# Group statistics joined by sums and TensorE, six denominator blocks taken in float32, and extra channels summed in two goes

**Profiler page.** The page is one execution under the profiler, slowest core; times in us unless marked ns, Lnnn a source line. Parts: engine busy times, 40 slices in busy tenths (PEclk is TensorE's granted clock), DMA queues, the critical chain, the costliest instruction groups (busy, mean ns, idle before and its releaser), DMA issues.

```text
span 966.8 us, 23997 instructions; the slowest of 8 cores (964.2 to 966.8 us)
## 1 busy us (share of the span) xinstructions
PE 838.3 (87%) x9914; PEld 822.7 (85%) x9914; DVE 842.7 (87%) x1149; ACT 729.5 (75%) x1247; POOL 708.5 (73%) x379
## 2 busy tenths in 40 slices
PE   0000399999999999999999889999999999999997
PEld 0000289999999999999999679999999999999996
DVE  4788967999999999999999958888888888888888
ACT  0000079888888888888886369899999999999984
POOL 0000179689999999999898465488888888888884
PEclk9999999999999999999999999999999999999999
DMA  9999502244445555200000002444444444222223
GB/s 276 342 337 336 170 2 91 68 166 166 160 166 180 181 181 180 91 2 2 1 2 2 1 1 91 181 168 182 171 180 171 179 173 179 86 88 89 82 90 159
DMA packets 9899, 129.84 MB, mean 134 GB/s; under 512 B 1216, under 2 KB 1472, under 8 KB 2240
## 3 DMA queue, kind: packets, MB, share of 16 engines
q1 hardware_dynamic: 9792, 128.31, 37.1%
HBM read 74.24 MB, written 54.07 MB: 133 GB/s over the span
## 4 chain that ended last, share of the span: by engine, by line
PE 77%; DVE 10%; DMA 10%; ACT 1%; issue 1%; SPq 1%; ACTq 0%; DVEq 0%
PE t_ps L610 22%; PE num_ps L685 21%; PE s_ps L646 18%; PE den_ps L666 15%; DMA tile<-x_dram 6%; DMA band_c<-bands_c_dram 4%; DVE stats L722 3%; DVE den_ps L798 2%; DVE shared L807 2%; DVE shared L814 1%; DVE mid L851 1%; PE num_ps L556 1%; ACT shared L506 1%; SPq L300 1%; DVE lane_mv L730 0%
## 5 line engine op out<-in xcount | busy, mean ns | idle before, releaser
L383 POOL TENSOR_TENSOR low<-mid 128x1024 bf16<-128x1024 f32 (+3 forms) x131 | 243.2, 1857 | 76.7 <-DVE mid L851 76.7
L685 PE MATMUL num_ps<-band_c,sT 128*128 128x120 f32 (+1 forms) x2048 | 252.7, 277 | 1.0 <-DVE tile L830 1.0
L610 PE MATMUL t_ps<-band_w,square 128*128 128x130 f32 (+1 forms) x2048 | 252.1, 276 | 1.7 <-DVE mid L851 1.6
L610 PEld LDWEIGHTS t_ps<-band_w,square 128*128 128x128 f32 (+1 forms) x2048 | 238.8, 187 | 2.8 <-DVE mid L851 1.8
L685 PEld LDWEIGHTS num_ps<-band_c,sT 128*128 128x128 f32 (+1 forms) x2048 | 239.0, 192 | 1.2 <-issue 1.2
L457 ACT ACTIVATE top<-t_ps,rvar_col 128x512 bf16<-128x512 f32 (+1 forms) x256 | 172.9, 688 | 44.9 <-PE t_ps L610 31.0
L722 DVE BATCH_NORM_STATS2 stats<-tile 128x6 f32<-128x384 f32 (+3 forms) x357 | 166.6, 522 | 25.9 <-DMA tile<-x_dram 25.9
L798 DVE SCALAR_TENSOR_TENSOR den_ps<-den_ps,shared 128x960 f32<-128x960 f32 (+1 forms) x129 | 143.1, 1109 | 49.7 <-ACT shared L512 49.4
L376 POOL TENSOR_TENSOR tile<-tile,shared 128x960 f32<-128x960 f32 x64 | 142.8, 2231 | 46.7 <-DVE shared L814 46.7
L851 DVE SCALAR_TENSOR_TENSOR mid<-t_ps,rvar_col,top 128x1024 f32<-128x1024 f32 (+3 forms) x131 | 164.0, 1254 | 11.1 <-ACT top L457 10.9
L506 ACT ACTIVATE shared<-den_ps 128x480 f32<-128x480 f32 (+1 forms) x254 | 131.6, 551 | 54.6 <-DVE den_ps L836 54.3
(11 more groups left out here) (71 smaller groups left out, 1222.3 us busy)
## 6 DMA issues: line engine op xcount, KB each, us to landing
tile<-x_dram SPq DMA_DIRECT2D x24, 2112.0 KB, 27.3
out_dram<-tile SPq DMA_DIRECT2D x15, 2112.0 KB, 7.1
first_layer_out<-tile SPq DMA_DIRECT2D x9, 2112.0 KB, 15.4
tile<-first_layer_out SPq DMA_DIRECT2D x9, 2112.0 KB, 9.3
tile<-x_dram SPq DMA_DIRECT2D x2, 1056.0 KB, 37.5
out_dram<-tile SPq DMA_DIRECT2D x3, 528.0 KB, 2.6
out_dram<-tile SPq DMA_DIRECT2D x2, 264.0 KB, 2.1
band_w<-bands_w_dram SPq DMA_DIRECT2D x1, 512.0 KB, 38.2
```

The lines of the kernel that those rows point to most:

```text
L383: nc.gpsimd.tensor_tensor(low[q % 2][0:n, bank], mid[q % 2][0:n, bank], top_half(mid[q % 2][0:n, :])[:, bank], ALU.subtract).then_inc(low_ ...
L610: last = nc.tensor.matmul(t_ps[0:n, into:into + WN], square[visit % 2][:, e * BSEG + (2 * b + r) * HALVES + j, 0:n], band_w[:, 1, j, at:at ...
L685: last = nc.tensor.matmul(num_ps[:, b * BANK + s * m:b * BANK + (s + 1) * m], sT[q % 2][0:n, pixels], band_c[0:n, at:at + m], start=(s == ...
```

**Starting point.**

- three runs: 968.46, 968.82, 969.37 us, median 968.82 us
- profiled execution: 968.74 us; span of the slowest core 966.8 us, of all cores 964.2 to 966.8 us
- busy, share of the span: PE 87%, DVE 87%, ACT 75%, POOL 73%
- block 0's den starts: 129.91 us
- layer 1's first den starts: 569.06 us
- granted clock of TensorE, mean by core: 0.996 to 0.997

**Computes.**

```python
def box_sum(x, axis, w):      # sliding sum of width w, zero padded
    ...
def conv_ref(x):              # WINDOW = (1, 5, 20)
    s = box_sum(x, 2, 5)
    num = box_sum(s * s, 3, 20)
    d = box_sum(box_sum(x * x, 2, 5), 3, 20)
    norm = c0[:, None] * c1[None, :]     # elements in each window
    return nan_to_num(num / (d * norm[None, :, :, None]), nan=1.0)

def gn(v, G=32, eps=1e-5):    # over H, W and 12 channels of a group
    m, s = mean(g, axis=(1, 2, 4)), var(g, axis=(1, 2, 4))
    return (g - m) / sqrt(s + eps)

x = x + conv_ref(gn(x))
x = x + conv_ref(gn(x))
```

**Patch.**

- **Constants.** Their loads go ahead of tile 6's instead of behind the last tile, and VectorE makes the bf16 copies of the bands during the opening.
- **Statistics.** bn_aggr (by group, over all columns so far, in two steps) goes away. bn_stats leaves triples (count, mean, count times variance). Now means are summed as they are (tensor_reduce) and by TensorE with constant weights; for the variance the squared deviations from an early mean ("shift") are summed, and TensorE sums them over partitions with the channels on the output's partitions, so that rstd comes out by channel and nothing is transposed but the mean. A last matmul takes off the shift's square. The early part (12 tiles) is joined while the rest comes in; in layer 0 at blocks 52 to 57, instead of one bn_aggr in each of the blocks 52 to 61.
- **Seams.** In the last tile of layer 0 the statistics of tile 15 are taken earlier, and 3 of 10 groups of the last tile's first part before block 63's arithmetic; block 63 goes by halves through Ln, Exp, the refinement, the weighing and the addition, as block 127 does.
- **PLAIN.** Blocks 0, 1, 62, 63, 64 and 127 don't cut t in parts: ScalarE writes t in float32 and den is made by 8 float32 matmuls instead of 24 bf16 ones.
- **Extra channels.** Sums over the first 240 and the last 16 image rows are made separately, in num's banks: raw sums before the statistics are ready, copied to SBUF by ScalarE; squares of the last 16 rows before block 0's t, the others behind block 0's den. VectorE mixes the large part behind block 0's refinement, and block 0's num waits for that. TensorE's order around a layer's first block is t, den, then t of the next.

```diff
-EARLY = [11, 12]
-WARM_UP = [10, 1]
+EARLY = 12
+REDUCE_AT = 52
+WARM_UP = 5
+PLAIN = [0, 1, 62, 63, 64, 127]
...
 @@ sync: constants ahead of tile SLOTS - 1 instead of behind the last tile
+                    if t == SLOTS - 1:
+                        sp.dma_start(identity[:], ...).then_inc(consts_landed, 16)
...
 @@ scalar
+                def keep_mean(layer):
+                    act.wait_ge(mean_given, layer + 1)
+                    nc.scalar.activation(mean_row[:].rearrange("p (k c) -> p k c", c=CG),
+                                         mean_ps.unsqueeze(2).to_broadcast([P, GROUPS, CG]), ACT.Copy
+                                         ).then_inc(mean_ready, 1)
...
-                        nc.scalar.activation(top[q % 2][0:n, bank], t_ps[0:n, bank], ACT.Copy, scale=rvar_col[0:n, :]
+                        into = mid if q in PLAIN else top
+                        nc.scalar.activation(into[q % 2][0:n, bank], t_ps[0:n, bank], ACT.Copy, scale=rvar_col[0:n, :]
...
                     squares(start)
+                    act.wait_ge(params_ready, 3 * layer + 1)
+                    take_t(start)
                     if layer == 0:
...
+                        square_extra(old)
                     squares(start + 1)
+                    act.wait_ge(params_ready, 3 * layer + 3)
+                    take_s(start)
+                    logs(start)
+                    powers(start)
...
 @@ tensor
+                def sum_wide(source, weights, ends, layer):
+                    n, last_one = IN[layer], layer == 1
+                    last = nc.tensor.matmul(var_ps[0:n, 0:1], source[:, 0:n], weights[:, 0:1], start=ends == "first",
+                                            stop=(ends == "last" and last_one), skip_group_check=True)
...
+                    sum_wide(tiles_wide, weight_tile, "first", layer)
+                    for i in range(2):
+                        sum_wide(part_wide[0][:, i, :], weights[0], "", layer)
+                    if layer == 1:
+                        warm_up(WARM_UP)
+                    pe.wait_ge(tile_measured, TILES * (layer + 1))
+                    for i in range(2):
+                        last = nc.tensor.matmul(mean_ps, weights[1][:], triples[:, :, columns[2 + i], 1], start=False,
+                                                stop=i == 1, skip_group_check=True)
+                    last.then_inc(mean_given, 1)
...
+                            if q in PLAIN:
+                                parts, band = (mid[q % 2][0:n, pixels],), band_c
+                            else:
+                                parts = (top[q % 2][0:n, pixels], top_half(mid[q % 2][0:n, pixels]),
+                                         low[q % 2][0:n, pixels])
+                                band = band_b
...
                     if q == 0:
-                        pe.wait_ge(extra_taken, 3)
...
+                        pe.wait_ge(extra_mixed, 2)
...
                     squares_summed(start)
+                    den_summed(start)
                     if layer == 0:
-                        extra_sums()
+                        pe.wait_ge(extra_squared, 2)
+                        pe.wait_ge(extra_mixed, 1)
+                        extra_matmuls(1, extra_sq, old, extra_summed)
...
 @@ vector
+                def join_tiles(layer):
+                    sum_triples(mean_sum[1], 1, REST)
+                    sum_triples(inner_sum[1], 2, REST)
+                    link(deviate_from_shift(late_dev, REST))
+                    link(nc.vector.tensor_tensor(late_dev[:], late_dev[:], late_dev[:], ALU.mult))
+                    link(nc.vector.tensor_reduce(outer_sum[1][:], late_dev[:], mybir.AxisListType.X, ALU.add))
...
                 def finish(layer):
-                    for k in range(GROUPS - layer):
-                        last = nc.vector.bn_aggr(lane_mv[:, k, :], stats[:, k, 6 * EARLY[layer] - 3:6 * COLUMNS])
...
+                    join_part(layer, 1).then_inc(last_deviated, 1)
+                    dve.wait_ge(mean_ready, layer + 1)
+                    link(nc.vector.tensor_tensor(shift[:], mean_ps, shift[:], ALU.subtract))
...
                 def cut_mid(q):
+                    if q in PLAIN:
+                        return
...
+                        if q in FIRST:
+                            approach(q)
+                            refine(q)
+                        if q == 0:
+                            dve.wait_ge(extra_summed, 2)
+                            mix_extra(slice(0, ROWS - TILE_ROWS))
...
+                        if q == NBLOCK - 1:
+                            dve.wait_ge(tile_measured, 2 * TILES - 1)
+                            join_tiles(1)
+                            dve.wait_ge(rows_out, end - BLOCKS + part_start[1])
+                            measure_part(0, 0, range(PART_SOON))
...
                     if layer == 0:
+                        last = measure_part(0, 0, range(PART_SOON, OUT[0] // CG))
+                        link(last)
+                        join_part(1, 0).then_inc(tiles_joined, 1)
+                        dve.wait_ge(rows_out, after(end - 1))
+                        measure_part(0, 1, range(OUT[0] // CG)).then_inc(tile_measured, 1)
```

More of the change, by code:

```diff
@@ L42 @@
 LAST_PARTS = [3, 1]
+PART_SOON = 3
 HALVED = 1
@@ L154, in similarity_layers_kernel @@
         dve_chain = sem("dve_chain")
-        sums_asked = sem("sums_asked")
-        sums_given = sem("sums_given")
+        early_summed = sem("early_summed")
+        early_mean = sem("early_mean")
+        early_deviated = sem("early_deviated")
+        early_squared = sem("early_squared")
+        tiles_joined = sem("tiles_joined")
+        last_deviated = sem("last_deviated")
+        shift_squared = sem("shift_squared")
+        mean_given = sem("mean_given")
+        mean_turned = sem("mean_turned")
+        variance_given = sem("variance_given")
         log_given = sem("log_given")
@@ L192, in place, with cuts_until, after @@
             return q // NBLOCK, tiles[tile_of(visit) % SLOTS][:, e * BSEG:(e + 1) * BSEG, :]
-        FIRST, ENDS, LAST = [0, NBLOCK], [0, NBLOCK, 2 * NBLOCK - 1], [2 * NBLOCK - 1]
+        FIRST, LAST = [0, NBLOCK], [NBLOCK - 1, 2 * NBLOCK - 1]
+        def cuts_until(q):
+            return sum(p not in PLAIN for p in range(q + 1))
+        def after(q):
+            return counted(q, LAST)
         def counted(q, halved):
@@ L372, in add_ratio @@
                 def add_ratio(q):
[L373 to L376, removed]
+                    for part in pieces(q, LAST):
+                        segs = slice(part.start * PSEG, part.stop * PSEG)
+                        rows = place(q)[1][:, segs, 0:OUT[0]]
+                        ratio = out_view(recip[q % RECIPS], 0).rearrange("p (s c) -> p s c", c=OUT[0])
+                        pool.wait_ge(weighed, counted_half(q, LAST, part.stop - 1))
+                        nc.gpsimd.tensor_tensor(rows, rows, ratio[:, segs, :], ALU.subtract).then_inc(rows_out, 1)
                 def cut_low(q):
+                    if q in PLAIN:
+                        return
                     n = IN[q // NBLOCK]
[L380 to L385, removed]
+                    pool.wait_ge(mid_cut, cuts_until(q))
+                    nc.gpsimd.tensor_tensor(low[q % 2][0:n, :], mid[q % 2][0:n, :], top_half(mid[q % 2][0:n, :]),
+                                            ALU.subtract).then_inc(low_cut, 1)
                 for layer in range(LAYERS):
@@ L581, in turn_means, with early_sums @@
-                def turn_means(layer):
-                    pe.wait_ge(mean_ready, layer + 1)
-                    nc.tensor.transpose(mean_turn_ps, mean_row[:, 0:P], identity[:]).then_inc(means_turned, 1)
-                def turn_deviations(layer):
-                    pe.wait_ge(sums_asked, 3 * layer + 3)
-                    nc.tensor.transpose(turn_ps, rstd_row[:, 0:P], identity[:]).then_inc(sums_given, 1)
-                def extra_sums():
-                    pe.wait_ge(extra_squared, 1)
-                    pe.wait_ge(params_ready, 2)
-                    for jo in range(HALVES):
-                        for ji in range(HALVES):
-                            last = nc.tensor.matmul(extra_ps[0][jo], band_w[:, 1, ji, jo * P:(jo + 1) * P],
-                                                    extra_sq[:, ji, :], start=(ji == 0), stop=(ji == HALVES - 1))
-                        last.then_inc(extra_summed, 1)
+                def early_sums(layer):
+                    pe.wait_ge(early_summed, layer + 1)
+                    nc.tensor.matmul(early_ps, weight_tile[:], mean_sum[0][:], start=True, stop=True,
+                                     skip_group_check=True).then_inc(early_mean, 1)
@@ new lines, in sum_wide @@
+                def sum_wide(source, weights, ends, layer):
+                    n, last_one = IN[layer], layer == 1
+                    last = nc.tensor.matmul(var_ps[0:n, 0:1], source[:, 0:n], weights[:, 0:1], start=ends == "first",
```

(68 more changed lines are left out.)

387 lines of the change are left out of this document (239 added, 148 removed).

**Effect.** Run time went up by 1.7%.

The changed kernel takes 984.97 us (984.4 to 985.3) beside 968.64 us for the kernel before: ratio 1.0169, 95% interval 1.0157 to 1.0181, so 16.3 us slower. The forecast was 961.5 us.

What follows compares the result with a forecast made beforehand. The prediction took TensorE as what the chain of waits runs through in both long stretches, with the change acting on three seams. Its terms, 0 + 0.5 - 8 + 0.2 = -7.3 us, gave 961.5 us, range 957.0 to 966.0.

Steps and rivals of the forecast that it cites:

- The opening: Opening to layer 0: block 0's num at about 133 us, so 0 us, with 2 either way.
- The seam between the layers: Layer 0 to layer 1, VectorE leading: gains sum to 9 us, less 1 for slower matmuls at a lower clock: 8.
- struck out 3 us of them: Behind block 63: a third of the statistics moves forward, bn_aggr goes, halves of block 63 overlap: 3 us gained.
- the missing cuts and transposes: Layer 1, mean to first den: 4 to 5 us instead of 10, counted as 2 us because the refinement is awaited.
- the ten bn_aggr: The ten blocks before the join between the layers: dropping their bn_aggr calls gives about 1.5 us net.
- a stall of the join: End of layer 0: a 1.25 us stall and the cut of blocks 62 and 63 go, about 2.5 us gained.
- The raw extra sums: Just ahead of layer 0's mean: 6.19 us of TensorE work leave the path.
- The constants: Start of the kernel: their earlier loads delay the last tile by some 2 us.
- The joins: Before layer 0's mean: VectorE puts about 3 us of them between its last statistics.
- den does come sooner: Start of layer 0: the variance, the scales and block 0's den come sooner; no separate size given.
- Float32 den: One den costs TensorE 1.78 us for 1.26 to 1.43: block 1 pays 0.5 us, the end 0.2.
- the way to a slower kernel: Opening's joins and block 0's num wait cost 5 us, blocks 52 to 57 hold VectorE, middle gains 3: 971 us; slower 0.06.

**Why the prediction was wrong.**

The forecast was 7.3 us faster; measured was 16.3 us slower, a ratio of 1.0169 (1.0157 to 1.0181).

**The main cause** is that the new order of work on TensorE, and in the opening on ScalarE too, now decides when the mean and the first num are ready at the two seams. The forecast followed VectorE and struck out work of it, and laid nothing of TensorE's queue beside it. The largest piece that a run shows is between the layers. Five dummy matmuls of warm-up stand behind the first sums and ahead of the mean's last matmul: they take 6.88 us at a low clock, while VectorE's statistics have been done since 567.2 us and the mean is given at 575.9. With the warm-up moved ahead of the wait, the kernel took 978.99 us beside 984.97, 5.2 us less by the ratios (1.0115 for 1.0169). With warm-up ahead of the sums in both seams it took 976.22 us (1.0092), 7.5 us less. The opening lost more than that, 9 us, and there the cause is read from the traces and only in part shown by a run.

**The seam between the layers, forecast at -8 us with the blocks ahead of it, measured at +7: 5 us behind block 63 and 2 ahead of it.** The step that failed: the forecast took the 5.67 us of statistics and 1.78 us of bn_aggr, struck out 3 us of them and counted nothing between VectorE's last statistics and the mean. In the kernel before the mean came 0.4 us behind bn_aggr; in the changed kernel it came 8.7 us behind the last statistics. Behind the mean, 2 us were counted for the missing cuts and transposes. Layer 1's first num came 12.2 us behind the mean beside 13.2 in the slowest cores of the two kernels; but seven of the eight cores of the kernel before needed only 11.6, and the changed kernel 10.8 on three cores and 12.2 on five. So that gain didn't come either.

**The blocks ahead of it.** For the ten bn_aggr -1.5 us were forecast; measured were +2.8 us up to block 61. The bn_aggr did hold VectorE up (6.65 us a block in the kernel before, 6.50 on average in the blocks ahead of them), but two instructions of the new joins took 2.25 and 1.50 us, where the same two take 0.51 and 0.17 in the opening: they ended with an addition of GpSimd that was running when they started. Written as copies with one strided operand, the first took 0.52 us; that and a third instruction brought back the 2.0 us between blocks 52 and 63 on every core (75.4 to 75.5 for 77.4 us), and 1.6 us of the time by the ratios. The Trainium skill, "SBUF — State Buffer", section "Who interferes with whom", states that a VectorE instruction with two SBUF inputs contends with a GpSimd instruction that reads SBUF, and that tensor_scalar can do so too in its two-port modes. This case's traces agree with the first by 2.25 against 0.52 us. A scaling of 11 contiguous numbers that took 1.50 us with one input fits the second, though no trace here shows in which mode it ran. The kernel before had such a wait too: its copy of 1.43 us at 536.3 us ended with GpSimd's addition, and the forecast booked it as a stall of the join. Its end and the missing cuts in blocks 62 and 63 were counted at 2.5 us; from block 61 to 63 the changed kernel gained 0.8.

**The opening, forecast at 0 us with 2 either way, measured at +9 us.** Four terms were wrong.

- The raw extra sums, 6.19 us just ahead of the mean, were taken off the path. They ended only 1.0 us behind VectorE's bn_aggr, so taking them off could free no more than that.
- The constants were priced at 2 us. Moved alone in the kernel before they cost 3.2 us (971.08 beside 967.9 us, ratio 1.0036).
- The joins were counted at 3 us of VectorE, which is what they took (3.0). TensorE's part was not: it has 24 records of small matmuls (12 matmuls) between the joined tiles and the end of the mean, 5.3 us at half the clock (0.43 us a pair of records, 0.22 at full clock). The mean ended at 122.5 instead of 116.9 us.
- Behind the mean, den does come sooner, as forecast: 8.5 us behind the mean for 13.0. But block 0's num came 10.5 us behind den for 3.3. In between stand ScalarE's row of work, the refinement and the mixing, and TensorE runs at a clock that was not priced: 1.00 from 117 to 135 us before, 0.50 to 0.59 after, so that t took 3.64 us for 1.79 at full clock.

The raw sums had also run straight into the mean's matmuls before. That their end leaves TensorE idle 3.1 us ahead of the sums was not seen; how much of the low clock comes from that is open.

**Float32 den, forecast as a cost of 0.5 us for block 1 and 0.2 at the end.** The price of one den was right (1.78 for 1.26 us); in the last block the first half took 1.16 for 0.76 us, 0.4 more instead of about 0.2. What these blocks save the changed kernel was counted too low: without float32 den in any block it took 994.25 us, 10 us more by the ratios. In each seam the cut by VectorE (1.3 us) and GpSimd (1.9 us) comes back on the chain, in front of a den that TensorE now makes ahead of the next block's t. Part of the 10 us thus only offsets what that new order would cost, and how much of it is a gain over the kernel before was not measured.

**That block 0's num waits for the mixing of the extra channels** was named as the way to a slower kernel, together with the joins, at 971 us. The wait is real (0.67 us at 140.8), but with the second go of the extra channels left out altogether, which brought num 6.1 us forward, the kernel took 983.44 us, 0.8 us less by the ratios and within the interval: ScalarE's row of work from block 0's t to block 2's t then holds TensorE. The joins did cost time in both places named, but the 3 us that were still counted as a gain in the middle did not come, and the measured time is 14 us above even this forecast.

**What stays open.** In the opening the mean is 5.5 us late. By the trace that is 3.4 us for the later tile and 3.0 for VectorE's joins, less the 3.4 that bn_aggr and the wait for the raw sums took before, plus 2.5 us between VectorE's last statistics and the mean. Another 3.5 us come between the mean and block 1, with the clock low. Three warm-up matmuls in the opening brought block 0's num 0.7 to 2.2 us sooner, depending on what it is compared with. Loading the constants last again takes back nothing that is clear of the noise: with the second seam mended as well, the kernel took 977.74 us (ratio 1.0099, 1.0082 to 1.0116), beside 978.99 (1.0115, 1.0097 to 1.0132) with only the warm-up of the second seam moved. VectorE was then done 4.4 us sooner, but the raw sums held the mean. No run of the changed kernel held the full clock through the whole opening, so what the clock alone costs there is not measured.

**What to carry to other kernels.**

Before a join is shortened, write down the queue of each engine from the last input to the first output, with the clock that the engine will have then: a matmul that is small in arithmetic costs 0.2 us at one clock and 0.4 at the other, and twelve of them in order are a stage of 2.7 to 5.3 us. Work that stands just ahead of a result on the chain is worth, when it is taken away, only what it lies behind the other engine's last input: here 1.0 us of 6.19. A warm-up belongs ahead of the wait for the data and should end close to it (0.45 us ahead of it all eight cores kept the full clock, 3.0 us ahead of it six did); behind the wait it is work on the path, at its dearest price. Work that is taken off an engine that idles may be what kept its clock up, and small VectorE instructions between SBUF tensors should be put where GpSimd is idle.

**What the runs showed of the hardware.**

- TensorE's clock fell to half while it was busy. With the constants loaded last it had no idle time from 110.6 to 122.8 us, from 119.2 us on with matmuls of 1 and 11 columns. The granted clock was 1.00 up to 122, 0.78 from 122 to 123 and 0.50 from 123 to 128 us, and the last pair of records ahead of the next wait took 0.41 us for 0.36. With warm-up ahead of the sums it started them at the full clock (1.00 from 113 to 117 us), idled 0.7 us in between, and was at 0.50 from 120.7 to 125.0 us, busy 4.29 of 4.30 us. The two levels are those of the Trainium skill, "TensorE: Matmul & The Clock Gate", Part 1, which names 1.2 and 2.4 GHz; the windows here show 0.50 and 1.00 of the latter.
- The same idle stretch does not end in the same clock on every core. In the run with the warm-up moved ahead, TensorE idled 3.0 us on all eight cores between the warm-up and the sums; the first pair of records took 0.39 us, as at full clock, on six of them, and 0.50 and 0.60 on two. In the opening of the changed kernel it took 0.39 us on the four cores that had idled 1.7 to 2.2 us, and 0.60 on the four that had idled 2.9 to 3.3.
- A VectorE instruction on 11 numbers of a partition took 1.50 us when a GpSimd addition of 960 was running, with two SBUF operands and with one alike (0.17 us for the first with GpSimd idle); one operand read with a stride did not wait (0.52 us for 264 numbers).
